# TensorE's steps of a layer normalization placed by time in the plan of its work

## What was changed

Each TensorE step of the normalization becomes an entry of its own in the plan (`centred`, `variances`, `h_product`), ready at a time counted from the landing of the chunk's load, with 2.0 us of TensorE's modelled time; the plan takes an entry that isn't a product ahead of products. ScalarE's and VectorE's steps get offsets in loads from a table: for chunks 0 to 3 the old ones (0, 1, 3), for chunks 4 to 7 one to three loads more (1, 3, 6), while the loads that those chunks are tied to come one or two positions earlier in their rows.

```diff
--- before.py
+++ after.py
@@ -19,13 +19,22 @@
 EVAC_AT = (LATE_ROW, 3)
 CH = G // 2
 HIGH_AT = (6, 4)
-NORM_AT = [(0, 0), (0, 3), (0, 6), (0, 9), (6, 8), (6, 12), (7, 4), (7, 8)]
+NORM_AT = [(0, 0), (0, 3), (0, 6), (0, 9), (6, 6), (6, 10), (7, 3), (7, 7)]
+EARLY, LATE = dict(square=0, relu=1, y=3, pe=(0.0, 0.5, 1.5)), dict(square=1, relu=3, y=6, pe=(0.0, 2.0, 4.0))
 NORM_ROWS = G // 2
 TAIL = [(0, 1), (1, 1), (2, 2), (4, 2), (6, 1), (7, 1)]
 CB = N // P // CH
 LN_EPS = 1e-5
 BN_EPS = 1e-5
 SLOPE = 0.01
+
+
+NORM_STAGES = ("centred", "variances", "h_product")
+
+
+def norm_offsets(t):
+
+    return EARLY if t < CH // 2 else LATE
 
 
 def kept_blocks():
@@ -127,7 +136,7 @@
 
 
 LOAD, TURN, FIRST, ADD, CLOSE, FOLD, PIECE = 2.49, 2.6, 1.25, 2.5, 1.5, 0.75, 2.1
-PRODUCT, COLD, PART, DEGREE, SCALE = 1.97, 3.6, 2.9, 1.5, 2.8
+PRODUCT, COLD, PART, DEGREE, SCALE, NORM = 1.97, 3.6, 2.9, 1.5, 2.8, 2.0
 
 
 def make_plan(steps):
@@ -164,7 +173,9 @@
                     start, u = max(start, r), d
         waiting.remove(u)
         pe_order.append(u)
-        if u["kind"] == "part":
+        if u["kind"] in NORM_STAGES:
+            now["pe"] = start + NORM
+        elif u["kind"] == "part":
             now["pe"] = start + PART
             parts_done.add(u["g"])
         elif u["kind"] == "deg":
@@ -217,6 +228,11 @@
         ld["nth"] = 1 if ld["before"] is None else ld["before"]["nth"] + 1
         occupant[s] = ld
         size = 1.0
+        if (step["g"], step["t"]) in NORM_AT and step["kind"] != "again":
+            t = NORM_AT.index((step["g"], step["t"]))
+            for kind, offset in zip(NORM_STAGES, norm_offsets(t)["pe"]):
+                at = max(now["load"], free_at[s] + TURN) + LOAD * (1 + offset)
+                waiting.append(dict(kind=kind, t=t, seq=-3, ready=lambda at=at: at))
         if step["kind"] == "far":
             size = ld["piece"][1] * ld["piece"][3] / (RB * TS)
         begin = max(now["load"], free_at[s] + TURN)
@@ -423,9 +439,9 @@
             if before["product"] is not None:
                 eng.wait_ge(used, before["product"]["m"] + 1)
 
-        def norm_at(n):
-
-            return norm_step.index(n) if n in norm_step else None
+        def norm_at(n, stage):
+
+            return next((t for t in range(CH) if norm_step[t] + norm_offsets(t)[stage] == n), None)
 
         def chunk(t):
 
@@ -472,7 +488,7 @@
             nc.gpsimd.memset(power[:], -0.5).then_inc(power_set, 1)
             pool.wait_ge(power_set, 1)
             for step in steps:
-                t = norm_at(step["n"] - 1)
+                t = norm_at(step["n"], "relu")
                 if t is not None:
                     pool.wait_ge(var_ready, t + 1)
                     if t >= 1:
@@ -596,15 +612,16 @@
                 mm.then_inc(x_mm, 1)
 
             pe.wait_ge(const_in, 32)
-            made = spreads = swaps = 0
+            spreads = swaps = 0
             for kind, u in pe_program:
-                if kind in ("product", "part", "deg"):
-                    n = u["load"]["n"] if kind == "product" else row_end[u["g"]]
-                    while made < 3 * CH and norm_step[made // 3] + made % 3 <= n:
-                        (centred, variances, h_product)[made % 3](made // 3)
-                        made += 1
                 if kind == "product":
                     product(u)
+                elif kind == "centred":
+                    centred(u["t"])
+                elif kind == "variances":
+                    variances(u["t"])
+                elif kind == "h_product":
+                    h_product(u["t"])
                 elif kind == "part":
                     half_sum(u["g"])
                 elif kind == "deg":
@@ -625,7 +642,7 @@
             act.dma_start(rs[:, 0:2 * P + F + 2], consts[:, P + F + 2:]).then_inc(const_in, 16)
             act.wait_ge(const_in, 32)
             for step in steps:
-                t = norm_at(step["n"])
+                t = norm_at(step["n"], "square")
                 if t is not None:
                     act.wait_ge(xc_mm, t + 1)
                     nc.scalar.activation(chunk(t), xc_t[:], ACT.Square).then_inc(sq_ready, 1)
@@ -704,14 +721,14 @@
                             dve.wait_ge(far_summed, g + 1)
                             nc.vector.scalar_tensor_tensor(deg[:, g % 2], dps[:, 0:RB], 1.0, farsum[:, g % 2],
                                                            ALU.add, ALU.add).then_inc(deg_ready, 1)
-                t = norm_at(step["n"] - 1)
+                t = norm_at(step["n"], "relu")
                 if t is not None:
                     dve.wait_ge(var_in, t + 1)
                     if t >= 1:
                         dve.wait_ge(rstd_ready, t)
                     nc.vector.tensor_scalar(var, var_mm[:, 0:CB], LN_EPS, None, ALU.add).then_inc(var_ready, 1)
                     nc.vector.tensor_scalar(chunk(t), xc_t[:], 0.0, None, ALU.max).then_inc(relu_ready, 1)
-                t = norm_at(step["n"] - 3)
+                t = norm_at(step["n"], "y")
                 if t is not None:
                     dve.wait_ge(x_mm, t + 1)
                     dve.wait_ge(rstd_ready, t + 1)
```

## The program it belongs to

```python
h = jnp.maximum(_layernorm(x, axis=-1), 0.0)
# layer:
A = A.at[idx, idx].add(1.0)
d = jax.lax.rsqrt(A.sum(axis=1))
A_hat = d[:, None] * A * d[None, :]
X = h @ W + b
out = A_hat @ X
mean = out.mean(axis=0); var = out.var(axis=0)
out = (out - mean) * jax.lax.rsqrt(var + BN_EPS) * gamma + beta
return x + jax.nn.leaky_relu(out, negative_slope=0.01)
```

## Baseline

| | before |
|---|---|
| time, median of 3 runs | 828.78 us (827.74 to 828.9) |
| the profiled execution's own time | 829.22 us |
| its span in the profile | 827.4 us |
| busy PE / DVE / ACT / POOL | 621.9 / 511.1 / 129.2 / 61.5 us |
| DMA | 332.38 MB, mean 402 GB/s |
| mean granted TensorE clock | 0.826 of full |

### Its profile

The page is one execution under the profiler, slowest core; times in us unless marked ns, Lnnn a source line. Parts: engine busy times, 40 slices in busy tenths (PEclk is TensorE's granted clock), DMA queues, the critical chain, the costliest instruction groups (busy, mean ns, idle before and its releaser), DMA issues.

```text
span 827.4 us, 11791 instructions
## 1 busy us (share of the span) xinstructions
PE 621.9 (75%) x4884; PEld 469.9 (57%) x4884; DVE 511.1 (62%) x520; ACT 129.2 (16%) x181; POOL 61.5 (7%) x62
## 2 busy tenths in 40 slices
PE   3541537283838769487979797989798989999893
PEld 2430415171727547356666676677767676788672
DVE  1645353736373782989797989998999980100213
ACT  4442525142413220100101000000000000000102
POOL 0200000000000110000101010000010001211300
PEclk9655666777787959679787888898999999999997
DMA  9999999999999989759999999999999999999996
GB/s 371 422 420 420 421 419 421 419 421 418 403 418 395 417 360 409 314 206 418 421 414 421 419 402 421 368 422 419 419 420 419 420 419 420 421 419 421 421 419 253
DMA packets 51284, 332.38 MB, mean 402 GB/s; under 512 B 5536, under 2 KB 5792, under 8 KB 16032
## 3 DMA queue, kind: packets, MB, share of 16 engines
q1 hardware_dynamic: 50944, 331.37, 97.3%
q10 hardware_dynamic: 288, 0.26, 0.1%
HBM read 329.52 MB, written 2.10 MB: 401 GB/s over the span
## 4 chain that ended last, share of the span: by engine, by line
issue 33%; PE 30%; DVE 23%; DMA 10%; POOL 2%; SPq 1%; ACT 0%; DVEq 0%; POOLq 0%; ACTq 0%
PE acc L531 26%; DVE racc L684 21%; DMA tiles<-adjt_dram 10%; PE dps L549 1%; POOL dinv L484 1%; DVE rs L696 1%; PE dps L558 1%; POOL y L488 1%; SPq L454 0%; DVE rs L691 0%; POOL rs L480 0%; PE acc L578 0%; PE acc L585 0%; DVE tiles L766 0%; PE acc L528 0%
## 5 line engine op out<-in xcount | busy, mean ns | idle before, releaser
L684 DVE TENSOR_TENSOR racc<-racc,tiles 128x1024 f32<-128x1024 f32 x340 | 418.3, 1230 | 55.5 <-DMA tiles<-adjt_dram 35.5
L531 PE MATMUL acc<-tiles,y 128*64 128x256 f32 x2048 | 267.0, 422 | 50.9 <-DMA tiles<-adjt_dram 35.1
L531 PEld LDWEIGHTS acc<-tiles,y 128*64 128x64 f32 x2048 | 188.1, 152 | 115.7 <-issue 43.2
L531 PE MATMUL acc<-tiles 128*64 128x256 f32 x2048 | 236.2, 386 | 0.0
L531 PEld LDWEIGHTS acc<-tiles 128*64 128x64 f32 x2048 | 165.4, 140 | 59.0 <-issue 6.7
L639 ACT ACTIVATE tiles<-tiles 128x2048 f32<-128x2048 f32 (+3 forms) x72 | 106.3, 1477 | 261.6 <-DMA tiles<-adj_dram 261.6
L543 PE MATMUL dps<-cst,tiles 128*128 128x1 f32 x256 | 49.1, 322 | 80.9 <-DMA tiles<-adjt_dram 80.9
L543 PEld LDWEIGHTS dps<-cst,tiles 128*128 128x128 f32 x256 | 47.9, 288 | 88.0 <-DMA tiles<-adjt_dram 88.0
L731 DVE TENSOR_TENSOR tiles<-acc,rs 128x256 f32<-128x256 f32 x16 | 6.7, 417 | 107.5 <-PE acc L531 107.5
L679 DVE TENSOR_TENSOR racc<-tiles 128x1024 f32<-128x1024 f32 x16 | 19.6, 1225 | 70.5 <-DMA tiles<-adjt_dram 69.8
L484 POOL TENSOR_TENSOR dinv<-deg,power 128x4 f32<-128x4 f32 x16 | 18.9, 1181 | 545.0 <-DVE deg L705 352.7
(11 more groups left out here) (57 smaller groups left out, 203.3 us busy)
## 6 DMA issues: line engine op xcount, KB each, us to landing
tiles<-adjt_dram SPq DMA_DIRECT2D x239, 1024.0 KB, 16.1
tiles<-adj_dram SPq DMA_DIRECT2D x37, 1024.0 KB, 24.1
tiles<-adjt_dram SPq DMA_DIRECT2D x34, 512.0 KB, 16.4
tiles<-adj_dram SPq DMA_DIRECT2D x20, 768.0 KB, 17.3
tiles<-adj_dram SPq DMA_DIRECT2D x4, 512.0 KB, 13.5
tiles<-xt_dram SPq DMA_DIRECT2D x2, 1024.0 KB, 26.9
y<-xs_dram SPq DMA_DIRECT2D x1, 1024.0 KB, 5.3
tiles<-xs_dram SPq DMA_DIRECT2D x1, 1024.0 KB, 5.2
```

The costliest lines, as they stand in the source:

```text
L531: mm = nc.tensor.matmul(row[F * h:F * (h + 1), :], y_rows(u["c"])[:, k, :], tile(ld)[:, k, HALF * h:HALF * (h + 1)], start=opens and k == ...
L684: nc.vector.tensor_tensor(racc[:], racc[:], tile(ld)[:, 2 * a:2 * a + 2], ALU.add).then_inc(summed, 1)
```

## Timing with the edit

The edit cost 1.3% of the run time.

The changed kernel takes 838.84 us (median of 4 runs, 837.68 to 840.24) against 828.26 us of the kernel before beside it (827.14 to 828.90): a ratio of 1.013, 95% interval 1.0106 to 1.0154. It is 1.3% slower, where faster was forecast.

A forecast was written before the change was run, and what follows sets the result against it. The kernel was taken as bound by its loads, 420 GB/s at full rate. Row 7's degree 11 us earlier and 0.3 us from row 6 gave 828.8 - 11.3 = 817.5 us, range 812.5 to 824.0.

The forecast's parts named there:

- the kernel is bound by its loads: Loads move about 420 GB/s at full rate; in windows from 300 to 380 us 19 us of transfer is lost.
- VectorE's 14.76 us wait for a variance: Before row 7's degree, VectorE stands 14.76 us at the variance; nearly all of that should go.
- row 7's degree would then come at 343 us instead of 354: Row 7's degree comes 11 us earlier, the first free slots move as far, leaving about 4 of the hole's 15.4 us.
- its last tile would land near 341 us: Row 7's last tile lands near 341 us, and the degree can't come before that and its close.
- no work is added: Centring, variances and product by h move ahead of waiting products, at the time of the landing, without added work.
- The way to the other side: TensorE stands before a variance or h product four times for some 3 us, products wait: 832 us; chance of slower 0.08.
- the gain from a shorter wait: With VectorE's variance wait nearly gone, 11 us come from row 7's earlier degree and 0.3 from row 6.
- the changed slots: In the slower case, slots come free later and the changed plan of slots opens another hole of like size: 832 us.

## Afterwards

### Why the prediction was wrong

Forecast was a gain of 11.3 us, from 828.8 to 817.5; the kernel lost 10.6 and took 838.8 us.

The main cause of the slowdown: the plan placed each step by a time alone, with no term for the engine whose result the step needs. In TensorE's fixed order, chunk 7's product by W now stands right behind the product that frees one slot and ahead of all the products that free the next ones, and it needs VectorE's maximum, which stands behind the load into that first slot. The engines run one after another around this ring. TensorE stood before it for 8.1 us, the load queue issued one load between 316 and 342 us, and the loads ran at 99 GB/s from 320 to 340 us where they run at 420 when fed. Putting that one step three products later, with nothing else edited, gave 828.6 us against the changed kernel's 838.8 (ratios to the kernel before of 0.9989, interval 0.9974 to 1.0005, and 1.013). Putting all the late steps three products later gave 824.0 us (0.9956, interval 0.9939 to 0.9973).

- Right: that the kernel is bound by its loads and the time is to be read as transfer lost near rows 6 and 7. The growth of the loss from 260 to 400 us, 10.6 us, is close to the growth of the span, 10.7 us.
- Right: that VectorE's 14.76 us wait for a variance would go. In the changed kernel the variance steps of chunks 6 and 7 have no idle time before them; VectorE stands before loads instead, for 6.0 and 10.1 us.
- Wrong, and the step that failed: that row 7's degree would then come at 343 us instead of 354, as its last tile would land near 341 us. The landing was taken as given. (The time was read from TensorE's own row at 339.7 us; with the tile's load issued at the same time, 324.2 us, TensorE took it from 336.0 us without a wait in another kernel, so it had landed by then.) But it landed so early only because TensorE had worked off nine products in a row from 303 to 321 us, and these free the slots of the loads up to that tile. With the late steps in between, those products came later, the closing tile's load was issued at 349.8 us instead of 324.2, and the degree came at 362.2. With chunk 7's product by W alone put back behind three products, the degree came at 349.0.
- Wrong with it: that no work is added, taken to mean that going first costs nothing. A step of 1 to 2 us ahead of products takes as much of TensorE's time as TensorE stands before it, 5.9, 4.4 and 8.1 us here, and what stands behind is held too. Not every such wait reaches the kernel's time: with the 8.1 us wait cut to 2.4 and two waits of 6.2 and 5.4 us left, the kernel took as long as before the change. The way to the other side that was named, TensorE standing before VectorE's results, is what happened. It was priced at 3 us a time and 832 us, and given 0.08; its closed ring through a slot and a load was not seen, though the list of which load waits for which product can be read from the plan.
- Half right: the gain from a shorter wait. With the new offsets and the loads they count from, but TensorE's old rule for taking the steps, and with the slots and the order of products as before, the kernel took 822.1 us, ratio 0.9932 (0.9912 to 0.9951). So there was a gain, half the size forecast. VectorE reaches the variance of chunk 6 with one more load added, and TensorE makes that variance one product sooner, so that VectorE waits 8.7 us and not 14.8. Even here, with the closing tile's load issued when it was before the change (324.2 us), the degree came at 348.5 and not at 343: VectorE was still behind with its adds, and TensorE stood 10.6 us for them. Placing by time with the old offsets, and the 11 loads that this plan gives another predecessor, took 833.5 us (1.0068, interval 1.0041 to 1.0095).
- Named only on the other side, and at nothing in the forecast: the changed slots. The plan moved 16 loads to other predecessors. With the steps taken by the old rule, those slots and the products' order of the changed plan cost 4.4 us (832.2 against 827.8 us). With the steps placed by time the slots help: taken back, the kernel took 860.4 us. The parts don't add up, since slots and order are planned for each other.

That an order can hold work back in this way is in line with the Trainium skill, PSUM — Partial Sum Buffer, section "Engine vs sequencer instructions": matmuls start and complete in program order. The trace agrees: with products whose blocks and y were there, TensorE did nothing from 329.0 to 337.1 us, and ran them from 339.1 us without a wait.

A part of the loss is the clock. TensorE stood from 314.6 to 319.1 us, and from 319 to 337 us its granted clock was 0.50, its lower level of 1.2 GHz, where it was 1.00 at the same time in the kernel before; the product that the load queue was waiting for took 3.68 us instead of 1.95. The windows of the changed kernel, then of the kernel before (the last three numbers are the granted clock, the DMA share and GB/s):

```profile
319.00:329.00 10.00, 9.25 (x34) 5.68 (x34) 8.56 (x9) 0.60 (x1) 1.12 (x1) 0.50 0.32 134
329.00:337.00 8.00, 0.01 (x1) 0.00 (x0) 3.09 (x4) 0.00 (x0) 0.48 (x1) 0.50 0.37 131
```

```profile
319.00:329.00 10.00, 10.00 (x80) 6.65 (x78) 3.77 (x5) 0.60 (x1) 1.64 (x1) 1.00 1.01 425
```

The Trainium skill, TensorE: Matmul & The Clock Gate, Part 1, has these same two levels, the lower one for an idle or cold array. The rows agree. No run held the clock up alone, so its share of the loss stays an estimate: 1.7 us for that product, and some 5 us over the five steps of the chain from 319.06 to 339.16 us (2.08, 1.91, 1.86, 3.68 and 2.07 us, against 1.16, 1.12, 1.05, 1.95 and 1.16 for such steps at 1.00). The kernel with the one step moved got back some of this as well: its clock from 319 to 329 us was 0.80. So what the moved step gave back is the wait together with the clock that follows from it.

What stays open: why the old slots cost the changed order 21 us and not some other sum. One hole of it was traced, from 280 to 300 us at 86 GB/s: there chunk 5's product by W stood 8.0 us in a ring of the same kind. No run took it alone. Open too is how the gain of 5.7 us divides between VectorE's later step and TensorE's sooner one.

### What to carry to other kernels

Before a step is put ahead of waiting work on an in-order engine, follow what it waits for all the way: if that lies behind a load, and the load behind a buffer that the held-back work frees, the engines run one after another around a ring. A time at which a load lands is a result of the order, not a fact to plan against (11.3 us of gain were forecast from a landing near 341 us, and the first half of that tile landed at 357.5): ask which instruction frees its buffer, and whether that instruction moves. And where a planner sets order and buffers together, test the halves of a change apart, as the gain (5.7 us here) may sit in the half that leaves the planner alone. Count where each step ends up, too: offsets of two loads more, from a chunk tied one load sooner, moved the maximum by one load.

### What the runs showed of the hardware

How many loads are queued decides how late a freed slot may come. In the changed kernel a 1 MB load issued when no other was under way landed after 4.76 us (329.09 to 333.86 us), while the median over the kernel's 1 MB loads of this kind is 16.3 us. An estimate from these two: with the queue as full as it is at the median, a product may free its slot some 11.5 us late before the transfers stop. Once the queue has run dry, a load issued alone costs 4.8 us, instead of the 2.5 us that 1 MB takes at 420 GB/s.
